# Second-layer attention: transposing the probabilities in two row halves, with a new order of the small jobs

### What is the reference?

```python
def _L1_xattn_ref(q, kv, Wq, Wk, Wv, Wo, bo):
    qh = (q @ Wq).reshape(B, N, 16, 64).transpose(0, 2, 1, 3)
    kh = (kv @ Wk).reshape(B, M, 16, 64).transpose(0, 2, 1, 3)
    vh = (kv @ Wv).reshape(B, M, 16, 64).transpose(0, 2, 1, 3)
    scores = jnp.einsum('bhnd,bhmd->bhnm', qh, kh) * 64 ** -0.5
    attn = jax.nn.softmax(scores, axis=-1)
    out = jnp.einsum('bhnm,bhmd->bhnd', attn, vh)
    return out.transpose(0, 2, 1, 3).reshape(B, N, 1024) @ Wo + bo

x = x + tanh(g_xattn[1]) * _L1_xattn_ref(layernorm(x), ctx, ...)   # 32 x 112 x 256
x = x + tanh(g_ffn[1]) * moe(layernorm(x))                         # router, 8 of 64 experts
```

### Which lines change?

- `prob` is turned two heads at a time (`turn_pair`). Each 112 x 128 piece becomes two transposes: rows 64 to 111 into one bank and rows 0 to 63 into the other, so 12 transposes for two heads in place of 6, each on one half of the array's rows.
- One pair is turned in front of each group of scores and one right behind it; the pairs stood apart, between the slots, before. Slots n+1, n+2, n+3 of a group and slot n+4 of the next now follow one another on PE without a turn or scores between them.
- ACT copies the two banks for two heads with two strided copies (128 x 288 and 128 x 384) in place of two of 128 x 336.
- The slots of `ORDER_C` are laid anew; ACT and DVE take the steps of a group in a new order.

```diff
 ORDER_C = [
-    (1, "post", "va1", "dve"), (2, "own", "v11", "act"), (2, "post", "wo", "dve"), (2, "own", "v10", "act"),
-    (3, "pre", "k0", "dve"), (3, "own", "v12", "act"), (4, "pre", "k2", "dve"), (5, "post", "lnT", "act"),
-    (5, "pre", "k4", "dve"), (6, "pre", "k1", "act"), (6, "pre", "k3", "dve"), (8, "own", "r0", "act"),
-    (8, "post", "router", "dve"), (9, "pre", "k5", "act"), (9, "pre", "xT", "dve"), (10, "own", "va0", "dve"),
-    (11, "pre", "q0", "act"), (12, "pre", "v00", "dve"), (12, "pre", "v01", "act"), (13, "pre", "v02", "act"),
-    (13, "pre", "k7", "dve"), (14, "pre", "q1", "act"), (14, "post", "rank", "dve"), (15, "pre", "k6", "dve"),
-    (15, "own", "r1", "act"),
+    (1, "post", "va1", "dve"), (2, "own", "v11", "act"), (2, "post", "wo", "dve"), (3, "own", "v10", "act"),
+    (3, "pre", "k0", "dve"), (4, "pre", "k2", "dve"), (5, "own", "v12", "act"), (5, "pre", "k4", "dve"),
+    (6, "post", "lnT", "act"), (6, "pre", "k3", "dve"), (6, "pre", "k1", "act"), (7, "pre", "xT", "dve"),
+    (8, "own", "r0", "act"), (8, "post", "router", "dve"), (9, "own", "va0", "dve"), (11, "pre", "q0", "act"),
+    (11, "pre", "v00", "dve"), (11, "pre", "k5", "act"), (13, "pre", "v01", "act"), (13, "pre", "k6", "dve"),
+    (14, "pre", "v02", "act"), (14, "post", "rank", "dve"), (15, "own", "r1", "act"), (15, "pre", "k7", "dve"),
+    (15, "pre", "q1", "act"),
 ]
...
+    UPPER, LOWER = slice(0, P // 2), slice(P // 2, NQ)
...
-                def turn(i, n):
-                    wait_kept(pe, i, n - 1)
-                    pe.wait_ge(exped, H * i + n + 1)
+                def turn_pair(i, n):
+
+                    wait_kept(pe, i, n)
+                    pe.wait_ge(exped, H * i + n + 2)
                     for c in range(KC):
-                        mm = pe.transpose(pt_bank[n % 2][:, c * NQ:(c + 1) * NQ],
-                                          prob[:, n % RING, c * P:(c + 1) * P], ident[:NQ, :NQ])
-                    mm.then_inc(turned, 1)
+                        for m in range(2):
+                            for b, part in ((1, LOWER), (0, UPPER)):
+                                size = part.stop - part.start
+                                at = (m * KC + c) * size
+                                mm = pe.transpose(pt_bank[b][:, at:at + size], prob[part, (n + m) % RING, c * P:(c + 1) * P], ident[part, part])
+                                if c == KC - 1 and m == 1:
+                                    mm.then_inc(turned, 1)
...
                         uses.run(hooks, i, n, par, first, last)
+                        turn_pair(i, n)
                         next_scores(i, par, g, last)
+                        turn_pair(i, n + 2)
                         uses.run(hooks, i, n + 1, par, first, last)
-                        turn(i, n)
-                        turn(i, n + 1)
                         uses.run(hooks, i, n + 2, par, first, last)
-                        turn(i, n + 2)
-                        turn(i, n + 3)
                         uses.run(hooks, i, n + 3, par, first, last)
...
                 def keep_turned(i, n):
-                    act.wait_ge(turned, H * i + n + 1)
-                    room_in_pT(act, i, n)
-                    nc.scalar.copy(pT[:, (H * i + n) % PT_RING, :], pt_bank[n % 2][:, :KC * NQ]).then_inc(kept_act, 1)
+
+                    room_in_pT(act, i, n + 1)
+                    at = (H * i + n) % PT_RING
+                    to = pT[:, at:at + 2, :].rearrange("p m (c q) -> p m c q", c=KC)
+                    for b, part in ((1, LOWER), (0, UPPER)):
+                        size = part.stop - part.start
+                        act.wait_ge(turned, H * i + n + 2 - b)
+                        nc.scalar.copy(to[:, :, :, part], pt_bank[b][:, :2 * KC * size].rearrange("p (m c q) -> p m c q", m=2, c=KC)).then_inc(kept_act, 1)
...
                         uses.run(hooks, i, n, par, first, last)
+                        keep_turned(i, n)
+                        tanhs(i, n, last)
                         next_exponentials(i, par, n, last)
-                        tanhs(i, n + 1, last)
+                        keep_turned(i, n + 2)
                         uses.run(hooks, i, n + 1, par, first, last)
-                        keep_turned(i, n)
-                        keep_turned(i, n + 1)
-                        next_exponentials(i, par, n + 1, last)
-                        tanhs(i, n + 2, last)
+                        for m in range(1, 4):
+                            next_exponentials(i, par, n + m, last)
                         uses.run(hooks, i, n + 2, par, first, last)
-                        next_exponentials(i, par, n + 2, last)
-                        next_exponentials(i, par, n + 3, last)
-                        tanhs(i, n + 3, last)
                         uses.run(hooks, i, n + 3, par, first, last)
-                        keep_turned(i, n + 2)
-                        keep_turned(i, n + 3)
...
-                        next_maximum(i, par, n, last)
-                        next_maximum(i, par, n + 1, last)
-                        next_maximum(i, par, n + 2, last)
-                        inverses(i, par, n + 1)
-                        uses.run(hooks, i, n + 1, par, first, last)
-                        parts(i, n + 1, par, first, last)
-                        next_maximum(i, par, n + 3, last)
...
+                        for m in range(4):
+                            next_maximum(i, par, n + m, last)
+                        for m in range(1, 4):
+                            inverses(i, par, n + m)
+                            uses.run(hooks, i, n + m, par, first, last)
+                            parts(i, n + m, par, first, last)
```

More of the change, by code:

```diff
@@ L1075, in layer1_phase @@
     PER = H // NG
-    DVE_KEEPS = ()
+    UPPER, LOWER = slice(0, P // 2), slice(P // 2, NQ)
     N_ROUTER = 11
@@ L1082, in loads @@
         return (j - par) * 8 + 16
-    def kept_by_dve(n):
-        return n % 4 in DVE_KEEPS
     def place(name):
@@ L1097, in layer1_phase @@
         assert place(one) < place(other)
[L1099 to L1103, removed]
     with ExitStack() as es:
@@ L1161, in layer1_phase @@
         scored, maxed, exped = sem("scored"), sem("maxed"), sem("exped")
-        turned, kept_dve, kept_act = sem("turned"), sem("kept_dve"), sem("kept_act")
+        turned, kept_act = sem("turned"), sem("kept_act")
         inverted, expanded = sem("inverted"), sem("expanded")
@@ L1175, in wait_kept @@
         def wait_kept(eng, i, n):
-            by_dve, by_act = kept(i, n)
-            wait(eng, kept_dve, by_dve)
-            wait(eng, kept_act, by_act)
+            wait(eng, kept_act, H * i + n)
         def freed(eng, j, name):
@@ L1454, in exponentials @@
                         wait(act, inverted, NG * (i - 1))
-                    wait(act, turned, H * i + n + 1 - RING)
+                    wait(act, turned, H * i + n - n % 2 + 2 - RING)
                     nc.scalar.activation(prob[:, n % RING, :NK], s_bank[r][:NQ, :NK], ACT.Exp, bias=nmax[:, r:r + 1],
@@ L1529, in body @@
                         n = 4 * g
+                        uses.run(hooks, i, n, par, first, last)
+                        keep_turned(i, n)
                         tanhs(i, n, last)
-                        uses.run(hooks, i, n, par, first, last)
                         next_exponentials(i, par, n, last)
-                        tanhs(i, n + 1, last)
+                        keep_turned(i, n + 2)
                         uses.run(hooks, i, n + 1, par, first, last)
-                        keep_turned(i, n)
-                        keep_turned(i, n + 1)
-                        next_exponentials(i, par, n + 1, last)
-                        tanhs(i, n + 2, last)
+                        for m in range(1, 4):
+                            next_exponentials(i, par, n + m, last)
                         uses.run(hooks, i, n + 2, par, first, last)
-                        next_exponentials(i, par, n + 2, last)
-                        next_exponentials(i, par, n + 3, last)
-                        tanhs(i, n + 3, last)
                         uses.run(hooks, i, n + 3, par, first, last)
-                        keep_turned(i, n + 2)
-                        keep_turned(i, n + 3)
                 for i in range(NB):
@@ L1560, in maximum @@
                     nc.vector.tensor_reduce(nmax[:, r:r + 1], s_bank[r][:NQ, :NK], AX, ALU.max, negate=True).then_inc(maxed, 1)
[L1562 to L1565, removed]
                 def inverse(i, par, g):
```

### What does the profiler show before the change?

One profiled execution on the slowest core, in us unless ns is written; L12 is line 12 of the kernel. 1 busy time (PEld: TensorE's weight loads), 2 busy tenths in 40 slices (PEclk: granted clock), 3 DMA queues, 4 the chain that ended last, 5 costly groups with the idle time before them and its releaser, 6 DMA issues. The chain is left out here.

```text
span 2413.2 us, 62831 instructions
## 1 busy us (share of the span) xinstructions
PE 2325.0 (96%) x19918; PEld 1793.5 (74%) x19919; DVE 1545.2 (64%) x4805; ACT 1543.3 (64%) x4682; POOL 757.2 (31%) x1087
## 2 busy tenths in 40 slices
PE   7999999999999799999999999999999969999986
PEld 5787787877877466767677667676766759999975
DVE  4777777777776356666666666666666654444447
ACT  2777777777776356656666665665666637787770
POOL 2000000000000013423433433342343347777771
PEclk8999999999999999999999999999999989999998
DMA  5111111111110501111111111111111077777779
GB/s 164 37 48 48 38 48 45 45 48 38 48 46 13 168 12 54 54 36 45 54 48 34 54 52 29 54 54 30 51 54 42 29 208 225 230 229 229 216 271 378
DMA packets 156447, 217.46 MB, mean 90 GB/s; under 512 B 25273, under 2 KB 120555, under 8 KB 156179
## 3 DMA queue, kind: packets, MB, share of 16 engines
q1 hardware_dynamic: 125474, 147.26, 20.7%
q0 software_dynamic: 26544, 60.21, 7.5%
q10 hardware_dynamic: 4160, 6.55, 0.7%
HBM read 121.88 MB, written 100.42 MB: 92 GB/s over the span
## 5 line engine op out<-in xcount | busy, mean ns | idle before, releaser
L766 ACT ACTIVATE prob<-bank,nmax 112x375 f32<-112x375 f32 x512 | 291.8, 579 | 83.1 <-DVE nmax L844 79.1
L1456 ACT ACTIVATE wup<-bank,nmax 112x375 f32<-112x375 f32 x512 | 294.4, 585 | 67.7 <-DVE nmax L1560 66.4
L844 DVE TENSOR_REDUCE nmax<-bank 112x1 f32<-112x375 f32 x512 | 254.9, 540 | 68.1 <-PE bank L588 68.1
L1560 DVE TENSOR_REDUCE nmax<-bank 112x1 f32<-112x375 f32 x512 | 255.6, 541 | 29.9 <-PE bank L1257 28.7
L1884 POOL DMA_INDIRECT expert_rows<-rows,ids x248 | 237.3, 957 | 78.6 <-issue 55.6
L1462 ACT COPY pT<-bank 128x336 f32<-128x336 f32 x512 | 201.2, 450 | 58.3 <-PE bank L1264 54.2
L1020 POOL TENSOR_TENSOR stats<-stats,neg_half 112x1 f32<-112x1 f32 x64 | 35.2, 549 | 616.2 <-DVE stats L874 612.2
L1320 PE MATMUL bank<-wup,wk 128*128 128x375 f32 x512 | 207.7, 499 | 4.4 <-DVE wup L1633 3.5
L595 PE MATMUL bank<-ident,prob 112*128 112x112 f32 x1536 | 199.6, 263 | 6.6 <-ACT prob L766 1.3
L1264 PEld LDWEIGHTS bank<-ident,wup 112*128 112x128 f32 x1536 | 163.1, 142 | 56.7 <-issue 34.7
L1849 POOL TENSOR_TENSOR stats<-stats,neg_half 112x1 f32<-112x1 f32 x64 | 35.7, 558 | 538.2 <-DVE stats L1591 536.2
(11 more groups left out here) (293 smaller groups left out, 5228.3 us busy)
## 6 DMA issues: line engine op xcount, KB each, us to landing
xr<-expert_rows SPq DMA_DIRECT2D x274, 129.0 KB
wup<-expert_results SPq DMA_DIRECT2D x14, 1024.0 KB, 18.1
wdn<-expert_results SPq DMA_DIRECT2D x14, 1024.0 KB, 20.5
wdn<-in_L_ffn_W_down_dram SPq DMA_DIRECT2D x8, 1024.0 KB, 12.1
expert_rows<-nowhere SPq DMA_DIRECT2D x56, 129.0 KB, 2.8
x_and_h_in<-stage SPq DMA_DIRECT2D x32, 224.0 KB, 2.4
xt<-x_and_h_in SPq DMA_DIRECT2D x32, 224.0 KB, 3.7
context_turned<-ctxT SPq DMA_DIRECT2D x32, 187.5 KB, 2.2
```

The lines of the kernel that those rows point to most:

```text
L766: nc.scalar.activation(prob[:, n % RING, :NK], s_bank[r][:NQ, :NK], ACT.Exp, bias=nmax[:, r:r + 1], accum_out=rsum[:, par, h:h + 1]).then_ ...
L844: nc.vector.tensor_reduce(nmax[:, r:r + 1], s_bank[r][:NQ, :NK], AX, ALU.max, negate=True).then_inc(maxed, 1)
L1456: nc.scalar.activation(prob[:, n % RING, :NK], s_bank[r][:NQ, :NK], ACT.Exp, bias=nmax[:, r:r + 1], accum_out=rsum[:, par, n:n + 1]).then_ ...
L1560: nc.vector.tensor_reduce(nmax[:, r:r + 1], s_bank[r][:NQ, :NK], AX, ALU.max, negate=True).then_inc(maxed, 1)
```

### How long did it take before?

| | us |
|---|---|
| median of 3 runs | 2414.81 |
| lowest, highest | 2414.45, 2418.47 |
| span of the profiled execution | 2413.2 |
| PE busy in it | 2325.0 (96%) |
| PEld / DVE / ACT / POOL busy | 1793.5 / 1545.2 / 1543.3 / 757.2 |

### Faster or slower?

The kernel now needs 3.6% more time.

| | us |
|---|---|
| median of 4 runs, changed kernel | 2502.79 (2500.97 to 2505.75) |
| median of 4 runs, kernel before | 2415.92 (2414.45 to 2418.47) |
| ratio, 95% interval | 1.0361 (1.0346 to 1.0375): slower by 87 us |
| span of the profiled execution | 2500.5 |

The account below looks back on a forecast made before the run. The prediction took PE to bound the second layer. It counted nothing for the row halves and added 1.4 us of lane waits in each of 32 sequences, about 45 us, for 2460 us, range 2385 to 2510 us.

Parts of the forecast that it names:

- PE bounds the stage, so each wait counts in full: Second layer: PE is busy 99.87 of 100 us, so each wait or column added or taken counts in full, 32 times.
- Slower, 2460 us, range 2385 to 2510: Whole kernel: 2460 us predicted, range 2385 to 2510; chance of slower 0.72, of the same 0.06, of faster 0.22.
- The two terms of the sum: Whole kernel: nothing counted for the row halves of the transposes, about 45 us added for waits on the lanes' banks.
- The halves gain nothing: Turns of two heads: 12 weight loads at 48 ns take 0.58 us, what 6 transposes take today; nothing counted.
- the 61 us: Turns: with both array halves fully side by side, 0.24 us less for a pair, 8 pairs, 32 sequences.
- The waits cost 1.4 us in a sequence, 45 us: Slots now running on without turns between: PE waits for lane banks, 1.4 us times 32, about 45 us.
- the discount: Lane waits: up to 3 us in a sequence taken as 1.4 us, since some only moves where PE waits already.
- The wait of k2 behind k0: k2 directly behind k0 in one lane: bank ready after 1.51 us, PE free after 0.65 us; costs about 0.86 us.
- seven further places: k4-k3, k3-xT, v12-lnT, k1-r0, v01-v02, v02-r1, r1-q1: one short job between two of one lane, missing 0.2 to 0.6 us each.

### Why the prediction came out as it did

The main cause of the 87 us is PE waiting for the two lanes, the single PSUM banks through which the small jobs (projections k, q and v, transposes r and so on) go: with the turns moved to both sides of the scores and the slots laid anew, up to eight small jobs follow one another, and a job finds the bank of its lane not yet copied out. PE's busy share fell from 99.87 to 93.17 of 100 us, and the idle time in front of k, v and r, none before, ends each time with a copy of DVE or ACT. Two runs show it as a cause: with one job, k2, put into the other lane alone the changed kernel took 2483.8 us, 19 us less; with some of ACT's lane copies put in front of two exponentials, and nothing else changed, it took 2475.1 us, 28 us less.

- *PE bounds the stage, so each wait counts in full.* This held. The distance from one sequence to the next grew by 2.55 us (35.59 to 38.14), and 32 times that is 82 of the 87 us.
- *Slower, 2460 us, range 2385 to 2510.* The measured 2502.8 us lies inside, near the upper end. The way was right, and so was the mechanism of the rise, waits for the lanes; the rise was about double the forecast one (87 against 45 us). The two terms of the sum were both off, in opposite directions, and it is luck that the time still lies inside: the waits at their measured size with nothing for the halves give 2554.9 us, above the range.
- *The halves gain nothing: 12 loads at 48 ns each take 0.58 us, as long as 6 transposes did.* This step failed. The pace was taken from loads that kept step with their products, 48 of them in 2.46 us, so it was no bound for loads alone. In the changed kernel 12 half loads begin and end within 0.45 us, and the pair holds PE for 0.41 us in front of the scores and 0.46 us behind them, where it was 0.57 us. With whole-array turns put back into the new places the kernel took 2554.9 us: the halves save 52 us, not far from the 61 us that the prediction gave as the most they could, but by another way. A pair saves 0.11 to 0.16 us and not 0.24; the scores, which the prediction left out, save too, 1.32 us against 1.46 for each of four groups in a sequence. The Trainium skill, in "TensorEngine Tiling (Array Packing)", section "Key Properties", says that different tiles can load weights and multiply in parallel; the trace agrees for the loads, 12 of 128 columns within 0.45 us where one alone is recorded at 0.14 us.
- *The gain was also tied to the place, which the prediction did not see.* With the halves alone, in the old places and the old order, the kernel took 2434.6 us, 18 us more than before. Standing between whole-array jobs a pair holds PE for 0.52 us and makes the k job in front of it 0.74 instead of 0.65 us long; next to the scores, which run in row halves too, turns, scores and turns take 2.19 us with halves and 2.76 us with whole-array turns. The Trainium skill, in "TensorEngine Tiling (Array Packing)", section "Key Properties", says that a change of the tiling mode drains TensorE; the 0.1 us on each side agree with it.
- *The waits cost 1.4 us in a sequence, 45 us.* This term was much too small, and the discount was the step that failed. All waits had been put at 3 us in a sequence and then cut to 1.4, as "some of it only moves where PE waits already"; but PE was busy for 99.87 of 100 us, so there was little to move. With whole-array turns in the new places, where no gain of the halves is in the number, the places and the order cost 138 us (2554.9 against 2417.0), 4.3 us in a sequence, more than the full 3.
- *Where the waits lie.* The wait of k2 behind k0 was foreseen at 0.86 us; the start-to-start distance is 1.43 instead of 0.65 us, 0.78 us. Of the seven further places that the prediction listed, four showed idle time in front of the job (0.18 to 0.68 us) and the other three next to none. What was not foreseen is ACT's program order: the lane copies of the last two slots of a group stand behind three exponentials. The turned normed row lay ready at about 1413.3 us and was copied at 1414.41 us, and that held back k1 by 0.42 us, a place that the prediction did not list; the longest idle time, 0.68 us in front of r1, ends with a copy that stands behind three exponentials too.

How the loss divides: with the old slot order put back alone the changed kernel took 2453.8 us, so the new order costs 49 us of the 87. The other 37 us come with the new places, after the gain of the halves. In that run's trace PE still stands idle for four lane copies in a sequence: 0.51 us for one that ACT runs behind three exponentials, 0.48 us for one that DVE runs behind four maxima, 0.32 and 0.26 us for the others. How much of the 37 is the order of ACT's and DVE's steps and how much the missing distance between jobs was not tried.

### What carries over to other kernels?

Work that stands between two users of one buffer is distance, and distance is part of the schedule: before moving a filler, list for each buffer what is left between two users of it, against the time from the end of the one to the empty buffer (here 0.78 us from the moment a k job frees PE until its bank can be used again; a k job holds PE for only 0.65 us). When the consumer that empties the buffer has an in-order queue, look at what stands in front of the copy in that queue as well. A rate read off a row in which the instructions keep step with something else is no lower bound for their cost.

### What did the runs show of the hardware?

- Twelve weight loads of 128 columns into alternating row halves took 0.45 us together, and the 12 transposes held PE for 0.41 us, against 0.57 us for 6 transposes over 112 rows.
- Changing between the whole array and row halves cost about 0.1 us on each side of a pair of turns (0.74 against 0.65 us for the job in front; 0.52 us for a pair with whole-array jobs on both sides, against 0.41 us with the scores behind it and 0.46 us with the scores in front). Grouped next to the scores, turns, scores and turns paid that price once for the three: 2.19 us against 2.76 us with whole-array turns.
- Two strided copies on ACT (128 x 288 and 128 x 384) took 0.78 us together, as two of 128 x 336 had (0.78 to 0.81 us): the new form costs ACT nothing.
